# Another order of turns in a four-layer graph network kernel

### Which function is being tuned?

```python
# layer 0: masked attention, 8 heads of 32, then a feed-forward part
scores = einsum('bhqd,bhkd->bhqk', q * scale, k); scores = where(allowed, scores, -inf)
ctx = softmax(scores) @ v
x = layernorm(x + ctx @ Wo.T + bo);  x = layernorm(x + relu(x @ W1.T + b1) @ W2.T + b2)
# layer 1: mean of neighbours' messages
out = relu(x @ W_upd + (adj.T @ (x @ W_msg)) / deg + bias)
# layer 2: graph attention by edge type, 4 heads of 64
weight = sum_t (adj == t+1) * (e_src[t][:, None] + e_dst[t][None, :])
out = layernorm(relu(softmax(where(adj == 0, NEG, leaky_relu(weight))) @ h + bias) + h)
# layer 3: masked attention, 8 heads of 32
out = softmax(where(adj > 0, q @ k.T / sqrt(32), NEG)) @ v @ Wo + bo
```

### Which lines change?

The same steps with the same instructions, in another order. Stage C begins a turn at step 18 (`slope 2`) of its list, where it began at step 27 (`exp 3`); B begins at `upd` in place of `msg`; D at the `top` before its first `turn`. The string is another one.

```diff
-FIRST_STEP = {"A": 0, "B": 22, "C": 27, "D": 16}
+FIRST_STEP = {"A": 0, "B": 23, "C": 18, "D": 15}
 UNROLLED = 4
-TURNS = ("CADADCBDDDADBABABABADDDADDBBDDCDADCBDACCDDDAACACBADCAABDCABDADADACADCCBDADBCACDDABCCDADDDBBADDAAAACA"
-         "CCAADADCCAADCDACDCAAABDCBABDBCDABAAAADCABACCCAABCDDBBCACADDCDABDDACCCCCCDBDBADCA")
+TURNS = ("ACCDDDDABBADAACBADADCBDDCADCCCDDBADABCDDCCABDDDCCCCDBABCCBCAAADDAADBDADCCBADDDDCDDABCDAACDABBCACCDDA"
+         "ADBDBCACAADCDBAAADAACAADDACBCDDABBBAADCBCDAABAAAADDAAADAACABBDADBDDDCACBDCACCCAC")
```

### Where does the old version spend its time?

How to read it: one execution, slowest core, us unless ns; L and a number is a source line. 1 busy time by engine, 2 the same in 40 slices (tenths; PEclk the granted TensorE clock), 3 DMA queues, 4 the chain that set the end, 5 groups by cost and what they waited for, 6 DMA issues and landing times.

```text
span 4389.4 us, 103189 instructions
## 1 busy us (share of the span) xinstructions
PE 4171.0 (95%) x27658; PEld 3232.8 (74%) x27658; DVE 3318.7 (76%) x13896; ACT 2809.9 (64%) x8326; POOL 1031.4 (23%) x974
## 2 busy tenths in 40 slices
PE   5899999999999999999999999999999999999986
PEld 4677777777777777777777777777777777777764
DVE  2678777778778777787778778787787777777763
ACT  2466666666666666666666666666666666666653
POOL 1222222222222222222222222222222222222210
PEclk7999999999999999999999999999999999999996
DMA  2010110110110110110110110110110110110100
GB/s 81 27 33 21 33 36 21 35 34 21 35 33 21 34 35 21 35 33 21 35 33 21 35 33 21 36 33 22 35 33 21 35 34 21 35 33 21 30 18 10
DMA packets 126361, 132.34 MB, mean 30 GB/s; under 512 B 7744, under 2 KB 124480, under 8 KB 125504
## 3 DMA queue, kind: packets, MB, share of 16 engines
q1 hardware_dynamic: 125632, 124.20, 8.9%
HBM read 107.40 MB, written 16.78 MB: 28 GB/s over the span
## 4 chain that ended last, share of the span: by engine, by line
PE 83%; DVE 7%; issue 6%; ACT 3%; DVEq 0%; DMA 0%; SPq 0%; ACTq 0%; POOL 0%; POOLq 0%
PE bank_B L478 27%; PE bank_A L478 16%; PE bank_D L478 14%; PE bank_C L478 7%; PE bank_D L577 6%; PE bank_A L577 5%; PE bank_B L518 2%; PE bank_C L577 1%; PE bank_D L592 1%; PE bank_A L592 1%; DVE pr_C L845 1%; ACT pr_C L432 1%; PE bank_D L518 1%; DVE qT_D L772 1%; DVE pr_D L780 1%
## 5 line engine op out<-in xcount | busy, mean ns | idle before, releaser
L437 ACT ACTIVATE pr_A<-pr_A,nmax_A 128x256 f32<-128x256 f32 x1024 | 508.0, 501 | 112.2 <-DVE nmax_A L780 112.2
L437 ACT ACTIVATE pr_D<-pr_D,nmax_D 128x256 f32<-128x256 f32 x1024 | 507.8, 500 | 7.8 <-DVE nmax_D L780 7.8
L478 PE MATMUL bank_B<-hT_B,w_s 128*128 128x256 f32 x2048 | 486.4, 381 | 0.0
L478 PE MATMUL bank_B<-w_s,ffT 128*128 128x256 f32 x2048 | 480.2, 382 | 0.0
L780 DVE CUSTOM_DVE_ANT_0 pr_D<-bank_D,mask_D 128x256 f32<-128x256 f32 x1024 | 377.1, 420 | 82.7 <-PE bank_D L478 74.4
L478 PEld LDWEIGHTS bank_B<-w_s,ffT 128*128 128x128 f32 x2048 | 378.9, 190 | 67.5 <-issue 21.2
L442 ACT ACTIVATE pT_D<-bank_D 128x512 f32<-128x512 f32 x512 | 294.9, 590 | 207.6 <-PE bank_D L577 205.0
L780 DVE CUSTOM_DVE_ANT_0 pr_A<-bank_A,mask_A 128x256 f32<-128x256 f32 x1024 | 376.0, 419 | 43.7 <-PE bank_A L478 43.7
L478 PEld LDWEIGHTS bank_B<-hT_B,w_s 128*128 128x128 f32 x2048 | 370.6, 191 | 42.5 <-ACT hT_B L413 1.0
L323 POOL TENSOR_TENSOR rstd_B<-var_B,power 128x2 f32<-128x2 f32 x192 | 153.6, 800 | 1030.2 <-DVE var_B L730 1030.2
L577 PE MATMUL bank_D<-ident,pr_D 128*128 128x128 f32 x2048 | 322.2, 282 | 38.8 <-issue 20.8
(11 more groups left out here) (165 smaller groups left out, 9502.2 us busy)
## 6 DMA issues: line engine op xcount, KB each, us to landing
adji_A<-adj SPq DMA_DIRECT2D x64, 256.0 KB, 2.7
xin_A<-x SPq DMA_DIRECT2D x64, 256.0 KB, 2.9
adji_B<-adj SPq DMA_DIRECT2D x64, 256.0 KB, 3.7
xin_B<-x SPq DMA_DIRECT2D x64, 256.0 KB, 3.9
adji_C<-adj SPq DMA_DIRECT2D x64, 256.0 KB, 4.0
adji_D<-adj SPq DMA_DIRECT2D x64, 256.0 KB, 3.9
out<-xo SPq DMA_DIRECT2D x64, 256.0 KB, 2.2
w_s<-w SPq DMA_DIRECT2D x2, 1024.0 KB, 8.2
```

The lines of the kernel that those rows point to most:

```text
L437: nc.scalar.activation(pr[s][:, h % GROUP, t, :], pr[s][:, h % GROUP, t, :], ACT.Exp, scale=-1.0, bias=nmax[s][:, h, t:t + 1], accum_out=r ...
L478: return nc.tensor.matmul(o, lhsT, rhs, start=start, stop=stop, **k)
```

### How long did it take before?

| what | value |
|---|---|
| time, median of 3 runs | 4388.87 us (4388.4 to 4391.25) |
| the profiled execution, its own time | 4391.15 us |
| its span | 4389.4 us |
| PE (matmul) busy | 4171.0 us, 95% |
| PEld (weight load) busy | 3232.8 us, 74% |
| DVE busy | 3318.7 us, 76% |
| ACT busy | 2809.9 us, 64% |
| POOL busy | 1031.4 us, 23% |
| DMA, mean | 30 GB/s |
| chain that ended last | PE 83%, DVE 7%, issue 6%, ACT 3% |

### Faster or slower?

Run time went down by 1.2%.

The new order takes 4343.8 us (4343.59 to 4345.74, 4 runs) against 4390.06 us (4388.4 to 4400.24) for the old one beside it: ratio 0.9884, 95% interval 0.9872 to 0.9897, or 46 us less. The prediction was 4400 us in a range of 4345 to 4450.

The account below looks back on a forecast made before the run. The prediction took TensorE to bound the steady part, busy 64.7 of 66 us a turn. Lost overlap +45 us and the vanished rows-copy wait -34 us gave +11 us, other waits 0 net: 4400 us, range 4345 to 4450.

Parts of the forecast that it names:

- TensorE bounds the steady part, and only its gaps and its overlaps can change the time: Steady turns: TensorE busy 64.7 of 66 us, VectorE 52.7; only idle gaps (about 1.3 us) and side-by-side matmuls matter.
- The joined pair of scores is worth nothing, because neighbours already run side by side: Scores of layers 3 and 0 on TensorE: already overlapped before, 1.16 us against 1.06 for one pair; counted 0.
- Layer 2's strips lose their overlap with layer 0's scores, +45 us: On TensorE, layer 2's strips and layer 0's last scores would run apart, 2.12 us against 1.41: 0.7 us a turn.
- The wait for the rows copy goes, -34 us: TensorE's wait for the copy of layer 2's rows would be covered by a norm and a turn: -34 us.
- The second scores of layer 3 may wait twice as long for VectorE: End of a turn: the wait for nmax_D, 20.6 us, may double; other waits may shrink, 0 net.
- Strongest way to the other side: nearly all waits hidden, less the lost overlap, 4350 us: TensorE's waits, 1.3 us a turn, nearly all hidden, less 0.7 lost overlap: 38 us less, about 4350 us.

### Why was the prediction wrong?

The new order took 4343.8 us, 46 less than the old one, and the forecast was 4400 us. The main cause of the 46 us: in the old order layer 2's strips (the matmuls that spread its row of edge terms over the array's output) stood directly behind its rows (the transposes that make it), and TensorE sat idle for 0.53 us in each turn until ScalarE had copied the transposed rows; then strips and layer 0's last scores, which use different rows of the array, overlapped only in part, 1.34 us from the first record to the next step where 1.09 us do. The new order has a norm (a transpose of layer 3's normalised input) in the waiting time and starts strips and scores together. From the start of the rows to the step behind the pair it is 2.25 us before (2126.51 to 2128.76) and 1.96 after (2172.74 to 2174.70), and the 1.96 hold a norm that took 0.44 us in its old place: 0.73 us less, of the 0.98 that a turn gained. With rows and strips brought together again in the new order, by TensorE's order alone, the kernel took 4391.42 us: the gain was gone.

Point by point:

- *TensorE bounds the steady part, and only its gaps and its overlaps can change the time.* Right. But the gaps are not its own: VectorE, busy for 52.7 of 66 us, decides through its order which of them can be closed, as the two runs at the end of this part show.
- *The joined pair of scores is worth nothing, because neighbours already run side by side.* Right. With the joining switched off the new order took 4345.76 us, ratio 0.9894 against 0.9884. The Trainium skill, in "TensorE: Matmul & The Clock Gate", Part 3, says that small matmuls on different tiles of the array run concurrently, and in "Why this matters for your kernels" that their starts are at most 4 ns apart. The traces agree with the overlap (both pairs in 1.09 us); the starts of the two stages' records lie 20 to 30 ns apart.
- *Layer 2's strips lose their overlap with layer 0's scores, +45 us.* This is the step that failed. It came from a miscount of the new string, with stage A's letters one step too far, which put a norm and other work of TensorE between the two. In the new kernel only steps of other engines stand between them, so they are neighbours, and better aligned than before: 1.09 us for both, against 1.34. The price was sound: with the strips really put apart, and the wait for the rows copy still filled, the kernel took 4410.25 us, 16 us above the old order beside it, where the two terms gave +45 - 34 = +11. Against the new order it is 66 us, 1.0 us a graph and not 0.7, because the pair in the old order was itself not fully overlapped.
- *The wait for the rows copy goes, -34 us.* Right: 33.8 us before, none after. The 0.25 us of better overlap come to 16 us more over 64 graphs. The norm takes 0.65 us there, for 0.44 elsewhere, but it starts 0.22 us behind the start of the rows, where the idle time began only 0.38 us behind it. Together that is the 0.73 us of the place, 47 us over 64 graphs.
- *The second scores of layer 3 may wait twice as long for VectorE.* Hardly: 25.7 us against 20.6, while the wait of layer 0's spread for VectorE's copy of the reciprocal sums, 23.4 us, went. Part of that worry came from the same miscount: one step of VectorE counted before the two tops stands behind them. Putting the norm back behind the spread cost nothing (4337.62 us).
- *Strongest way to the other side: nearly all waits hidden, less the lost overlap, 4350 us.* This was near the result by luck, since two errors cancelled: it hid far more waiting than the new order does (TensorE still sits idle for 187 us of the 218 before), and it charged a lost overlap that was not lost.

Without the wrong term the sum would have been 4389 - 34 = 4355 us, and 4339 with the better overlap; the measured 4343.8 us lies between. The rest of the steady gain (0.98 - 0.73 = 0.25 us a turn) and the 6 us that the longer end costs were not taken apart.

The wait for the rows copy could not be priced from its row alone, though. In the old order, with 1.8 us of feed-forward matmuls put into that wait, the wait and the partial overlap vanished and the kernel was slower, 4430.99 us (ratio 1.009). The strips came 1.1 us later, VectorE had the sum that reads them next in its order and sat idle for 1.02 us, and its tops and z came late: TensorE then waited 0.62 and 0.36 us for them. (A top is VectorE's pass over masked scores that finds the row maxima; z is the normalised input.) With VectorE's order changed so that the tops and z come before the sums, the same TensorE order took 4343.66 us, 87 us less, as fast as the new kernel. The new kernel has both halves too: the filler before the strips, and VectorE's add, statistics and tops of other stages before the sum. VectorE's half alone gave nothing: the run with rows and strips together, 4391.42 us, kept it.

### What carries over to other kernels?

When an order is given as a string of turns, write out the per-engine sequence by program and not by hand, and leave out the steps that do not touch the engine: neighbours on an engine may be several letters apart, and a count that was one step off turned the sign of this forecast. Filling a wait on the bounding engine can cost more than it gives when what it delays is next in another engine's order; look at what reads the delayed result and give that engine other work first. Price an overlap from the start of the first record to the start of the next step: a pair can overlap in part, and the lost part does not show as idle time.

### What did the runs show of the hardware?

Matmuls on different 32-row strips of the array overlapped in both orders of the program that were run. With layer 3's four matmuls (eight records) issued first and layer 0's four behind them, layer 0's first record still started 0.03 us after layer 3's first (2146.71 and 2146.68), ahead of six of layer 3's eight records, and all were through in 1.09 us, as when the program interleaved them. The Trainium skill, in "TensorE: Matmul & The Clock Gate", Part 3, "The mechanism", says that matmuls start and end strictly in program order; by the starts recorded in this trace they do not across row strips, and 1.09 us for both, where one pair alone took 1.06, agrees with the trace. The ends are modelled in these profiles and show nothing on their order. Strips and scores, of different stages and banks, did the same.

How much of two such groups overlaps followed from how far apart they started: 0.02 to 0.03 us apart they took 1.09 us together, 0.11 us apart 1.17, and 0.28 us apart 1.34, each time the 1.06 us of one alone and the lag of the second. Three lags are all that the runs hold.
